# Mixture of experts behind two attention layers: expert 0 given at least four tiles, mask work split anew, weight loads and small steps reordered

**Trace summary.** One profiled execution on the slowest core, in us unless ns is written; L12 is line 12 of the kernel. 1 busy time (PEld: TensorE's weight loads), 2 busy tenths in 40 slices (PEclk: granted clock), 3 DMA queues, 4 the chain that ended last, 5 costly groups with the idle time before them and its releaser, 6 DMA issues.

```text
span 1094.8 us, 24779 instructions
## 1 busy us (share of the span) xinstructions
PE 1033.0 (94%) x9672; PEld 838.8 (77%) x9673; DVE 646.1 (59%) x1227; ACT 311.3 (28%) x523; POOL 151.4 (14%) x198
## 2 busy tenths in 40 slices
PE   5879999899999999999999999978899999999995
PEld 5768888788888888888888878746778787778784
DVE  4668887764554545454553657787664565564652
ACT  4233334221111212121121122221353454253432
POOL 0000010000000000000000002242333333333332
PEclk9989999999999999999999999989899999999999
DMA  7000030001100100001100422142553554653332
GB/s 263 13 3 10 5 101 2 3 1 59 39 1 3 55 18 26 1 2 59 39 1 1 144 81 83 72 137 88 135 173 59 163 126 96 171 166 64 89 61 44
DMA packets 45157, 72.74 MB, mean 66 GB/s; under 512 B 6433, under 2 KB 14753, under 8 KB 45089
## 3 DMA queue, kind: packets, MB, share of 16 engines
q1 hardware_dynamic: 28576, 43.53, 11.7%
q0 software_dynamic: 7920, 18.76, 9.2%
q10 hardware_dynamic: 8592, 9.44, 2.7%
HBM read 53.56 MB, written 18.16 MB: 66 GB/s over the span
## 4 chain that ended last, share of the span: by engine, by line
PE 76%; DVE 12%; issue 4%; DMA 4%; ACT 3%; POOL 0%; DVEq 0%; ACTq 0%; POOLq 0%; SPq 0%
PE proj L768 13%; PE proj L769 13%; PE proj L770 13%; PE core L1561 6%; PE core L1563 6%; PE core L1562 6%; DMA moe_xg<-xn_dram,moe_place_in 3%; PE proj L161 3%; PE proj L162 2%; PE proj L163 2%; PE core L237 2%; PE core L824 2%; PE core L254 1%; PE turn L811 1%; PE turn L1548 1%
## 5 line engine op out<-in xcount | busy, mean ns | idle before, releaser
L1561 PE MATMUL core<-moe_ew_hi,moe_xgt_hi 128*128 128x512 f32 x280 | 115.7, 413 | 3.2 <-DVE moe_half_gelu L1893 2.2
L1563 PE MATMUL core<-moe_ew_hi,moe_xgt_lo 128*128 128x512 f32 x280 | 111.4, 398 | 0.0
L1562 PE MATMUL core<-moe_ew_lo,moe_xgt_hi 128*128 128x512 f32 x280 | 111.3, 397 | 0.0
L768 PE MATMUL proj<-xt_hi,sa_wq_hi 128*128 128x512 f32 x256 | 102.2, 399 | 0.0
L769 PE MATMUL proj<-xt_lo,sa_wq_hi 128*128 128x512 f32 x256 | 100.0, 391 | 0.0
L770 PE MATMUL proj<-xt_hi,sa_wq_lo 128*128 128x512 f32 x256 | 99.8, 390 | 0.0
L768 PE MATMUL proj<-sa_wo_hi,sa_ot_hi 128*128 128x512 f32 x240 | 97.1, 405 | 0.0
L769 PE MATMUL proj<-sa_wo_lo,sa_ot_hi 128*128 128x512 f32 x240 | 93.6, 390 | 0.0
L770 PE MATMUL proj<-sa_wo_hi,sa_ot_lo 128*128 128x512 f32 x240 | 93.6, 390 | 0.0
L1006 DVE TENSOR_TENSOR sa_qt<-proj,consts 128x512 f32<-128x512 f32 x64 | 44.1, 689 | 77.0 <-PE proj L770 77.0
L1014 DVE TENSOR_TENSOR x<-proj,x 128x512 f32<-128x512 f32 x64 | 43.7, 682 | 68.7 <-PE proj L770 68.6
(11 more groups left out here) (266 smaller groups left out, 2183.9 us busy)
## 6 DMA issues: line engine op xcount, KB each, us to landing
moe_gu_raw<-experts_dram SPq DMA_DIRECT2D x34, 512.0 KB, 7.0
moe_dn_raw<-experts_dram SPq DMA_DIRECT2D x14, 512.0 KB, 5.7
out_dram<-x SPq DMA_DIRECT2D x4, 1024.0 KB, 4.5
x<-x_dram SPq DMA_DIRECT2D x1, 3072.0 KB, 14.3
raw<-aq_dram ACTq DMA_DIRECT2D x3, 1024.0 KB, 5.1
raw<-ao_dram ACTq DMA_DIRECT2D x3, 1024.0 KB, 5.4
xn_dram<-x SPq DMA_DIRECT2D x3, 1024.0 KB, 6.5
raw<-xq_dram ACTq DMA_DIRECT2D x4, 256.0 KB, 6.1
```

The source lines that it names most:

```text
L768: pe.matmul(out, lhs_hi, rhs_hi, start=first, stop=False)
L1561: pe.matmul(to, lhs_hi[:, c, :], piece_hi, start=(c == 0), stop=False)
L1562: pe.matmul(to, lhs_hi[:, c, :], piece_lo, start=False, stop=False)
L1563: mm = pe.matmul(to, lhs_lo[:, c, :], piece_hi, start=False, stop=(c == KC - 1))
```

**Old kernel.**

- median of three runs: 1099.79 us
- the profiled execution's own time: 1096.54 us
- span of the profile: 1094.8 us
- PE (TensorE matmul) busy: 1033.0 us, 94% of the span
- DVE (VectorE) busy: 646.1 us, 59%
- ACT (ScalarE) busy: 311.3 us, 28%
- POOL (GpSimd) busy: 151.4 us, 14%
- tile gathers from `xn_dram` (L1443): 36, each 1096 ns of POOL
- PE share of the chain that ended last: 76% (DVE 12%, issue 4%, DMA 4%)
- PE busy, 750 to 770 us: 14.78 of 20.00 us, granted clock 0.90
- PE busy, 800 to 1000 us: 192.73 of 200.00 us, granted clock 1.00 in each part

**Computes.**

```python
x = x + xattn(layernorm(x), ctx_512, ...)
x = x + attn(layernorm(x), ...)
x = x + ffn(layernorm(x), ...)

def ffn(x, ...):                       # G=4, S=512, F=512, E=8, H=512, k=2
    logits = einsum('gsd,de->gse', rms_normed(x) * router_scale / sqrt(F), router_logits)
    probs = softmax(logits)
    _, choices = approx_max_k(logits, k=2)
    weights = probs / sum(one_hot(choices).sum(-2) * probs)
    # every token goes to its two experts; tokens are sorted by expert
    gate_out = ragged_dot(sorted_xs, w_gate, tokens_per_expert).reshape(-1, 2, H)
    activation = gelu(gate_out[:, 0]) * gate_out[:, 1]
    expert_outputs = ragged_dot(activation, linear, tokens_per_expert) * per_expert_scale
    return (expert_outputs, back in token order, times combine_weights).sum(over the 2 choices)
```

**Patch.** GpSimd's fourth gather is put ahead of the wait for the table. `HEAD` gets a third number, 4, and expert 0's count is raised to at least 512 after group 3. Of group 3's masks GpSimd makes all of the second choice, where VectorE made half of them. SyncE requests the gate and up weights of expert e+1 ahead of the down weights of expert e. On ScalarE and VectorE a few calls of the start change places.

```diff
--- before.py
+++ after.py
@@ -1165,7 +1165,7 @@
 GELU_C, GELU_A = float(np.sqrt(2.0 / np.pi)), 0.044715
 
 
-HEAD = (2, 3)
+HEAD = (2, 3, 4)
 
 
 def mixture_of_experts(nc, mem, experts, route_consts, xn_dram, out_dram):
@@ -1292,8 +1292,9 @@
         m = early_hots[:, TOPK + j, :] if g < 2 else late_hots[:, 2 * TOPK + 2 * (g % 2) + j, :]
         return m.rearrange("p (t s) -> p t s", s=E * COLS)
 
-    VECTOR_HOTS = [[(0, range(SOME))]] * 2 + [[(0, range(SOME)), (1, range(SOME // 2))]] * 2
-    POOL_HOTS = [[(1, range(SOME))]] * 2 + [[(1, range(SOME // 2, SOME))]] * 2
+    FIRST_CHOICE, SECOND_CHOICE = [(0, range(SOME))], [(1, range(SOME))]
+    VECTOR_HOTS = [FIRST_CHOICE, FIRST_CHOICE, FIRST_CHOICE + [(1, range(SOME // 2))], FIRST_CHOICE]
+    POOL_HOTS = [SECOND_CHOICE, SECOND_CHOICE, [(1, range(SOME // 2, SOME))], SECOND_CHOICE]
 
     def hots_until(share, g):
         return sum(2 * len(tiles) for part in share[:g + 1] for _, tiles in part)
@@ -1396,8 +1397,8 @@
             load_down(1)
             load_gate_up(2)
             with sp.Fori(2, E - 1) as e:
+                load_gate_up(e + 1)
                 load_down(e)
-                load_gate_up(e + 1)
             load_down(E - 1)
             sp.wait_ge(last_added, 16)
 
@@ -1434,7 +1435,7 @@
             return pool.value_load(table[0:1, bass.ds(COL_AT + s, 1)], min_val=0, max_val=E * COLS - 1)
 
         def gather(s, known=NT):
-            at = s if isinstance(s, int) and s < HEAD[1] else column(s)
+            at = s if isinstance(s, int) and s < HEAD[2] else column(s)
             pool.tensor_copy(place_in[:, :], slot_row[:, bass.ds(at, 1)]).then_inc(picked, 1)
             pool.wait_ge(picked, s + 1)
             at_least(pool, t1_full, s)
@@ -1479,9 +1480,9 @@
         pool.wait_ge(xn_out[3], 16)
         pool.wait_ge(weight_out[2], 16)
         pool.wait_ge(slot_done, 3)
+        following(3)
         pool.wait_ge(table_done, 1)
         before_last = pool.value_load(table[0:1, LAST_AT:LAST_AT + 1], min_val=2 * E - 2, max_val=NSLOT - 4)
-        following(3)
         scatter(0)
         with pool.Fori(4, before_last + 3) as s:
             following(s)
@@ -1709,14 +1710,14 @@
                 act.activation(ew_hi[0][:, part, :], gu_raw[:, chunk * CH:(chunk + 1) * CH, :], ACT.Copy).then_inc(dn_hi, 1)
 
         def rest():
+            tokens_out(2)
             exponent(EARLY, 1)
-            tokens_out(2)
             logits_out(2)
             tokens_out(3)
-            exponent(MID, 2)
+            logits_out(3)
             act.sem_inc(y_done, 1)
             inputs_high(0)
-            logits_out(3)
+            exponent(MID, 2)
             square_gate(0)
             exponent(LATE, 3)
             tanh(0)
@@ -1962,8 +1963,8 @@
             locate(2)
             at_least_so_many(2, HEAD[1] * P)
             hots(2, slice(0, 1))
+            inputs_low(0)
             below_top(MID, 2)
-            inputs_low(0)
             capture(0)
             move_weight(0)
             hots(2, slice(1, 2))
@@ -1973,10 +1974,11 @@
             cubic(0)
             times_gate(0)
             locate(3)
+            at_least_so_many(3, HEAD[2] * P)
             inputs_low(1)
+            gelu(0)
             capture(1)
-            rows_of_slots(2, slice(*HEAD))
-            gelu(0)
+            rows_of_slots(2, slice(*HEAD[0:2]))
             activate(0, 0)
             move_weight(1)
             hots(3)
```

**Effect.** Change in run time: -0.98%.

The median fell from 1099.57 us (four runs, 1097.62 to 1100.02) to 1089.03 us (four runs, 1085.63 to 1089.99). The ratio is 0.9902, with a 95% interval of 0.9877 to 0.9927. The forecast was 1089 us. Later, beside the experiments, 19 more runs of the kernel before had a median of 1098.08 us, so about 1.5 us of this fall lie in how its first four runs came out.

A forecast was written before the change was run, and what follows sets the result against it. TensorE was taken to bound the kernel, standing idle where the change acts. The start's 5 us and 5 us of later gather waits sum to 10 us: 1099.8 - 10 = 1089.8, say 1089 us, range 1083 to 1096.

The forecast's parts named there:

- Weights requested right ahead of a gather slow it, and TensorE waits: Later expert changes: 3 MB of loads issued right ahead slow five gathers; the new order saves 5 of 6.8 us waited.
- The fourth gather stood behind the table: Expert stage start: issued without the table, the gather lands before TensorE asks; the following down projection starts 4 us earlier.
- Small steps put forward in the start: Start: the reordered steps bring the first projections forward by about 2 us.
- GpSimd's doubled share of the masks: Last masks of the start: GpSimd's doubled share takes back about 1 us of the reordered steps' 2 us.
- Four tiles for expert 0: Expert 0's count: it has five tiles already, so its floor of four adds no tile.
- Weight loads that slow other gathers: Six expert changes: earlier loads slow the gather ahead; with longer masks holding the table, 1103 us; slower by over 0.2% 0.04.

**Why the sum of the prediction was right and its shares were not.**

The time was forecast at 1089 us and came out at 1089.03 us, from 1099.57 us before. The main cause of the gain is the order of the weight loads. With these two lines swapped alone the kernel took 1088.84 us (ratio 0.9919, interval 0.9896 to 0.9942). With everything else and the old order it took 1096.60 us (ratio 0.9990, interval 0.9973 to 1.0007).

The shares below are read from traces. The layers ahead of the change end up to 3.5 us apart from one execution to the next, so each trace is counted in two stretches: the start, from the last layer norm's aggregation to the first tile of expert 1, and the rest, from there to the end of the span. The rest took 297.87, 298.48 and 298.89 us in the three traces with the old order of the loads, and 289.84, 289.52 and 290.21 us in the three with the new one.

**Weights requested right ahead of a gather slow it, and TensorE waits.** This was predicted, and it was right, but it was undersized. The prediction gave it 5 us, of 6.8 us that TensorE waits for five gathers. The rest became 8.03 us shorter with the full change and 8.35 us with the loads alone. The waits vanished altogether. They had cost more than their own length, as the transposes behind them ran slower: 0.66 us where they take 0.44 us otherwise. These lines are from the chain of waits of the kernel before, around the second of the five.

```profile
860.97 6.87 DMA moe_xg<-xn_dram,moe_place_in
867.84 0.04 issue
867.89 0.66 PE turn L1548 x4
```

Five times 0.22 us are 1.1 us, and with 6.8 us of waiting that makes 7.9 us, close to the measured 8.0 to 8.35 us. That the bytes ahead of the gather matter is shown by the kernel that moved only two of the four gate and up loads: its first such gather took 5.39 us, against 6.60 us before and at most 4.2 us after the full change, and no matmul waited any more. It took 1090.93 us. (With all loads moved and the masks shared as before, one gather still took 5.5 us, without a wait of TensorE; why is open.) Late weights weren't the reason: ScalarE, which rounds them, waits for no load from 795 us on in the kernel before. The gathers go through the software queue q0 and the weights through q1 (16.78 MB from 793 us on, which is 32 loads of 512 KB). The Trainium skill, page "DMA: Bandwidth & Descriptors", section "Queues, rings and completion order", says that each DMA engine takes turns between its queues packet by packet; the 5.39 and 6.60 us agree with a gather that shares the engines, but no run here resolves single packets.

**The fourth gather stood behind the table.** The step was right as a reading: issued ahead of it, the gather is in time, and the wait of 4.96 us goes (0.21 us with the early gather alone, none with the full change). The price was wrong. The prediction gave 4 us to it, and the kernel with this alone took 1097.00 us (ratio 0.9992, interval 0.9973 to 1.0010). Its trace has a start that is 1.2 us shorter. The failed step was to count the 4 us as kept once the down projection behind ScalarE's first copy of rows starts earlier. (That copy is of the first tile's rows, tile 0; the prediction calls it tile 1.) In the trace of this run that down projection, the second tile's, starts 2.9 us earlier, and the fourth tile's gate product 4.3 us earlier. But the scatter of the first tile still needs the table, the copy of the second tile's rows waits until the output row buffer is released behind that scatter, and ScalarE's rounding and VectorE's splitting of the next expert's weights stand behind the copy. The third tile's down projection then waits 2.56 us instead of 0.79 us, which takes 1.8 us back. The matmuls behind that wait ran at a granted clock of 0.62 where it was 1.00 before, which takes another 1.3 us.

**Small steps put forward in the start.** The prediction said that they bring the first projections forward by 2 us. They did not: the first projection began 15.50 us after the last layer norm's aggregation, and 15.63 us before the change. TensorE turned the last tokens earlier and then waited longer for VectorE's choices, 1.50 us instead of 0.70 us; behind that wait the router's eight matmuls took 5.09 us at a granted clock of 0.70, and 3.60 us at 1.00 before. Yet the start did become about as much shorter as forecast, for another reason. It took 78.46 us with the early gather alone and 76.71 us with the small steps as well, the masks shared as before in both, 1.75 us less. The first projections themselves ran faster: the matmuls of the first started 0.24 us apart instead of 0.44 us (granted clock 1.00 instead of 0.59), so that the second tile's began 26.28 us after the aggregation instead of 27.95 us. A kernel with the old order of these steps (the one with half of the loads moved) also had the clock at 1.00 there in its trace, and began the second tile at 26.37 us. So most of this gain goes with the clock and not with the order as such. All three traces with the new order had it, and one of four with the old; whether the order brings it about isn't shown.

**GpSimd's doubled share of the masks.** The prediction took off 1 us; it was 2.4 us. With the masks shared as before, the rest of the change kept, the start fell from 79.07 to 76.71 us. TensorE stood idle for 4.69 us ahead of the fourth inversion with GpSimd making all eight masks of the second choice, and not at all with four. The median was 1085.54 us against 1089.03 us, though the intervals of the ratios (0.9859 to 0.9912, and 0.9877 to 0.9927) overlap. The other seven masks took GpSimd 0.59 to 1.06 us each, where VectorE starts one every 0.2 to 0.4 us. The fifth of the eight took 2.41 us, and it ran from 751.52 us on, while VectorE split weights from 751.19 to 753.55 us:

```profile
751.19 2.36 DVE L1758 TENSOR_TENSOR moe_ew_lo<-moe_gu_raw,moe_ew_hi 128x1024 fp32r<-128x1024 f32 x2
751.52 2.41 POOL L1309 TENSOR_SCALAR moe_late_hots<-moe_con,moe_row 128x128 fp32r<-128x128 f32 x1
```

The Trainium skill, page "SBUF — State Buffer", section "Who interferes with whom", says that a VectorE instruction with two SBUF inputs contends with a GpSimd instruction that reads SBUF, and that the second one waits. The trace agrees: this mask ends 0.4 us after the split, and it took 1.8 us more than its like. No run here moves the split away from the masks, so that it caused the long one isn't shown by an experiment.

**Four tiles for expert 0.** The prediction said that this adds no tile. The matmuls with the gathered input stayed at 280 per pass, 8 for each of 35 tiles.

**Weight loads that slow other gathers.** The prediction's way to a slower kernel named six expert changes at which the earlier loads might slow a gather; the two swapped lines run five times. The gather issued 2.5 us behind the first of the loads did take longer, 4.2 us against a median of 3.5 us, but TensorE waited for none.

In sum, the start was forecast at 4 + 2 - 1 = 5 us and gave 1.2 + 1.75 - 2.4, that is 0.6 us, in the traces, and the loads were forecast at 5 us and gave 8.0 us. The forecast total held because the two errors offset each other, and that it fell so close is luck (the prediction's own sum was 1089.8 us): the traces give 8.6 us in all, and against the 19 later runs of the kernel before, with a median of 1098.08 us, the fall is 9.05 us and not 10.5 us. One caution belongs to the figures of the start: it took 79.67, 79.71 and 78.57 us in three traces of kernels that are alike in it, so differences of 1 us there are not firm, and the 1.2 us and 1.75 us are little above that. The 8 us of the loads stand clear of it. So do the 2.4 us of the masks: two kernels with the doubled share had 79.07 and 79.18 us, and up to the third group's inversion the trace with the masks shared runs within 0.1 us of theirs.

**What to carry to other kernels.**

When small gathers that TensorE waits for share the DMA engines with bulk loads, request each bulk load as soon as its buffer is free, in the order in which the buffers come free, and not in the order of the computation: here two swapped lines spread 3 MB over more time and gave 8 us. Before a wait is priced, follow what stands behind it for two more tiles: an instruction that still needs the late value (here a scatter behind the table) can bring the wait back. Work moved from VectorE to GpSimd must be priced at GpSimd's own times (here 0.59 to 1.06 us a mask), and checked for what VectorE does beside it (here one mask took 2.41 us next to a split of weights).

**What was not expected of the hardware.**

TensorE's clock fell behind a short wait. After the change its wait ahead of the ranks was 1.50 us instead of 0.70 us, and the granted clock of the next 5.1 us was 0.70, as the windows of before and after show (PE, PEld, DVE, ACT and POOL busy, granted clock, DMA share, GB/s):

```profile
725.20:729.00 3.80, 3.80 (x12) 0.88 (x11) 2.73 (x15) 0.00 (x0) 1.81 (x4) 1.00 0.61 199
```

```profile
727.60:732.70 5.10, 5.10 (x10) 0.81 (x9) 4.24 (x21) 0.00 (x0) 2.95 (x4) 0.70 0.38 120
```

It is so in every trace: in the three with the new order of the small steps the wait was 1.50 to 1.67 us and the router's eight matmuls behind it took 5.09 to 5.30 us, and in the four with the old order 0.69 to 0.70 us and 3.60 us. The runs don't tell whether the wait or the rest of the new order makes the difference.

The clock is also not the same in every execution. Behind the same wait of about 2.7 us ahead of the first projection, in kernels with the same code there, the granted clock over the next 8 us was 0.59 in the trace of before, 0.60 with the loads alone and 0.59 with the early gather alone, and 1.00 with half of the loads moved. In the last one the second tile's projections began 1.6 us earlier than before, and the start was 1.1 us shorter. What decides between the two levels, 1.2 and 2.4 GHz, these runs don't tell.
